# Two of four attention denominators from an exact mask and split products, and a set of reorderings, in an encoder and gated network on eight cores

## The chip, the cores and the metric

One Trainium2 chip, all 8 of its cores. Each core runs the same program on one of eight batch elements; no data passes between cores. The metric is device microseconds of the slowest core, the median of several executions. Before the change: 180.29 us, the median of 3 runs (180.07 to 182.33).

## The reference, cut to what matters

Each batch element is x of T = 1024 tokens by D = 128 features. L = 4 encoder layers with H = 16 heads of DK = 8, then a gated network with hidden width 512:

```python
x = sqrt(D) * layernorm(x) + sinusoidal_embedding          # head
for l in range(4):                                          # encoder
    h = layernorm(x, ln1_s[l], ln1_b[l])
    q, k, v = h @ Wq + bq, h @ Wk + bk, h @ Wv + bv         # 16 heads of 8
    qp, kp = elu(q) + 1, elu(k) + 1
    kv   = einsum('bshd,bshm->bhmd', kp, v)
    ksum = kp.sum(over tokens)                              # one number per feature
    z    = 1 / (einsum('blhd,bhd->blh', qp, ksum) + 1e-6)   # the denominators
    x    = x + einsum('blhd,bhmd,blh->blhm', qp, kv, z) @ Wo + bo
    x    = x + relu(layernorm(x, ln2_s[l], ln2_b[l]) @ W1 + b1) @ W2 + b2
x1 = x_in + layernorm(layernorm(x, lnf_s, lnf_b))           # x_in: the input
h = silu(n @ w1.T * s1) * (n @ w2.T * s2)                   # n = layernorm(x1)
h = gelu(gelu(h @ h1.T * sh1) @ h2.T * sh2)
out = x1 + layernorm(h @ w3.T * s3)
```

## The kernel before, in words

**Layout.** Activations stand transposed, 128 features on the partitions and 1024 tokens in the free dimension. Work goes by four segments of 256 tokens (SEGS; functions take s = 0 to 3) or two tiles of 512 (TILES; t = 0, 1). PSUM has eight banks of 128 x 512.

**Order.** There is no planner. The order of each engine's queue is written out by hand at the end of the file, one block for each of SP (loads and stores), GpSimd, ScalarE, VectorE and TensorE, and every function begins with waits on semaphores. An instruction that waits holds everything behind it on its engine. Function names begin with the engine's (`pe_`, `dve_`, `act_`, `pool_`); `lo`, `folds` and `plus` take the engine as an argument.

**Exact products.** A product of two F32 operands is called four-pass in the text; in the trace it is two instructions. Where a product has to go faster, an operand is split: a high half in type fp32r, rounded by the engine that writes it, and a low half, the full value less the high half. Products of fp32r operands are called one-pass and are one instruction. The subtractions that make low halves are done on VectorE (where the full value comes from PSUM) or on GpSimd (weights, and normalized activations).

**Head.** The input is normalized (`dve_norm0`, L241), transposed on TensorE (`pe_transpose0`), and the embedding is added (`dve_embed`, L248), which gives xc. For each segment ScalarE squares xc (`act_square`, L454), TensorE sums the squares over the features (`pe_var`, L593), ScalarE takes logarithm (`act_ln_var`, L460) and exponential (`act_rstd`, L465), and VectorE multiplies: `dve_hi` (L324) writes the high half, `dve_full` (L331/L334) the full value, `lo` (L341) the low half; `lo` of segments 0 to 2 is GpSimd's, that of segment 3 VectorE's. Later normalizations go the same way.

**Folded weights.** Scales and biases of the layer normalizations are folded into the next layer's weights. `folds` writes a diagonal matrix, `pe_fold` (L581) multiplies it by the weights, in two groups (n = 0 for queries, keys and values, n = 1 for W1) of two halves each, and `dve_fold_add` (L301) adds the bias row `br`. `plus` (L293) adds a unit matrix to the columns for queries and keys of that row, which puts 1 under each exponential. `dve_row_sums` (L308) and `pool_centre` (L521 and L524) take the mean off W2 and Wo. The weights' high halves are ScalarE's, their low halves GpSimd's (`pool_w_lo`, L529); the network's weights fw get theirs in between, ScalarE writing fhi and GpSimd flo (`pool_f_lo`, L545), and VectorE reduces each block of flo to its largest magnitude (`dve_low_max`, L406), which decides at the end of the encoder whether low halves of these weights are needed. For these inputs they are not, as they are -1, 0 and 1.

**Attention of a layer.** Keys and values of a segment come from one-pass products (`pe_kv_hi`, `pe_kv_lo`), queries of a tile from `pe_q_hi` and `pe_q_lo` (L616). `pe_kvsum` (L649) multiplies keys by values, with two columns of ones beside the values, so that column D of the bank KVSUM holds the key sums. `dve_kv_masks` (L365, L366) then writes two matrices: kbc, the block mask of the heads times the key sums, and kvm, the masked key-value sums. For each segment `pe_den` (L658) multiplies kbc by the queries qp, four-pass, which gives the denominators spread over each head's 8 rows. ScalarE takes their logarithm (`act_ln_den`, L490) and the exponential of its negative (`act_rz`, L496), VectorE multiplies by qp (`dve_qz`, L381). Meanwhile `pe_kvt` transposes kvm, `pe_m` multiplies it by Wo, and `dve_kvo` copies the result; `pe_out` (L677) multiplies that by qz and `dve_add_attn` (L386) adds it to xc. The feed-forward part follows: `pe_w1_hi` and `pe_w1_lo` (L699, L700), ReLU on ScalarE with the high half (L502), the low half on VectorE straight from PSUM (`dve_relu_lo`, L393), `pe_w2_tile` and `pe_w2_seg`, `dve_add_ffn` (L399).

**Network.** `pe_network` runs after the encoder: final normalization (`dve_u`, `dve_vf` L793, `dve_x1` L875, `dve_xn`, `dve_xlo` L913), gated products, `dve_gate` (L970) and `gate_lo` (L982, on GpSimd for some blocks and on VectorE for others), two hidden layers (`pe_hidden`, one-pass products of high halves at L918 and of low halves at L923), and the way down. `pool_rsqrt` (L779, L781) takes reciprocal roots of variances on GpSimd.

The functions that the change touches, with what calls them:

Of the kernel before, what the change touches and what calls it, by code (L numbers as in the profile page):

```python
# [16 lines left out]
P = 128  # L17
NT = 512
TILES = T // NT
SEG = 256  # L20
# [49 lines left out]
def encoder_ffn(nc, x, consts, embed, wpack, vecs, brow, fpack, out):  # L70
    with ExitStack() as ctx:
# [38 lines left out]
        xn0 = qp  # L110
        kbc, kvm, kvt = sb("kbc", [P, P], F32, lay), sb("kvm", [P, P], F32, lay), sb("kvt", [P, P], F32, lay)
# [38 lines left out]
        kbc_done, kvm_done, kvt_done, kvo_done = sems("kbc_done kvm_done kvt_done kvo_done")  # L150
        lnden_done, rz_done, qz_done = sems("lnden_done rz_done qz_done")
# [207 lines left out]
        def dve_kv_masks(l):  # L359
# [6 lines left out]
            dve.tensor_tensor(kvm[:, :], bank(KVSUM)[:, 0:D], mask, ALU.mult).then_inc(kvm_done, 1)  # L366

# [111 lines left out]
        def act_q(l, t):  # L479
            act = nc.scalar  # L480
            act.wait_ge(q_mm, TILES * l + t + 1)
            after(act, qz_done, SEGS * (l - 1) + (t + 1) * SPT)
            act.activation(qp[:, tile(t)], bank(Q[t]), ACT.Exp, bias=-1.0).then_inc(expq_done, 1)

# [168 lines left out]
        def pe_den(l, s):  # L653

            pe = nc.tensor
            pe.wait_ge(kbc_done, l + 1)
            pe.wait_ge(qp_done, TILES * l + s // SPT + 1)
            pe.matmul(bank(DEN[s])[:, 0:SEG], kbc[:, :], qp[:, seg(s)], start=True, stop=True).then_inc(den_mm, 1)  # L658
# [356 lines left out]

        def pe_hidden2(t, lo, blocks):
# [123 lines left out]
        def pe_network(lo):  # L1140
# [8 lines left out]
            pe_hidden1(0, lo, range(KB - 1, KB), range(2))  # L1149
            pe_xnt(3)  # L1150
            pe_hidden1(0, lo, range(KB - 1, KB), range(2, 3))
            pe_gated(1, lo, range(2))

            pe_hidden1(0, lo, range(KB - 1, KB), range(3, KB))
            pe_gated(1, lo, range(2, KB))
# [16 lines left out]
        with nc.Block() as block:  # L1172
# [96 lines left out]
            def _(act):  # L1269
# [9 lines left out]
                for l in range(L):  # L1279
# [8 lines left out]
                    act_ln_var(2 * l, 2)  # L1288
                    act_square(2 * l, 3)
# [15 lines left out]
                    if l == 0:  # L1305
                        act_constants()
                    act_w2_hi(l)
                    if l > 0:
                        act_f_hi(f_slots(l - 1)[2:])
                    act_ln_den(l, 0)  # L1310
# [76 lines left out]
            def _(dve):  # L1387
# [16 lines left out]
                dve_aggregate0(3)  # L1404
                dve_norm0(2)
                dve_norm0(3)
                for l in range(L):
# [11 lines left out]
                    else:  # L1419
                        dve_hi(0, 0)  # L1420
                        dve_full(0, 0)
                        dve_embed(2)
                        dve_embed(3)
                        dve_hi(0, 1)
                        dve_full(0, 1)
                    dve_hi(2 * l, 2)
# [6 lines left out]
                    lo(dve, 2 * l, 3)  # L1433
                    if l == 0:
                        dve_fold_add(0, 1)
                    dve_kp(l, 0)
                    dve_kp(l, 1)
                    dve_qp(l, 0)
                    if l == 0:
# [232 lines left out]
```

## Time and profile before

| | before |
|---|---|
| median of 3 runs | 180.29 us (180.07 to 182.33) |
| the profiled execution's own time | 179.94 us |
| its span on the slowest core (core 4) | 178.2 us |
| spans of the 8 cores | 177.4 to 178.2 us |
| mean granted TensorE clock of the cores | 0.993 to 0.998 |
| TensorE matmul (PE) busy | 169.9 us, 95% |
| TensorE weight load (PEld) busy | 144.4 us, 81% |
| VectorE (DVE) busy | 138.9 us, 78% |
| ScalarE (ACT) busy | 128.0 us, 72% |
| GpSimd (POOL) busy | 80.9 us, 45% |

Where the time lies, in us from the span's start, by the view of busy times by stretch:

| stretch | what | us | PE | DVE | ACT | POOL |
|---|---|---|---|---|---|---|
| 0.0 to 12.0 | head | 12.0 | 10.9 | 8.7 | 6.0 | 5.3 |
| 12.0 to 20.5 | layer 0 up to its key-value sums | 8.5 | 7.9 | 6.5 | 5.5 | 2.2 |
| 20.5 to 40.7 | rest of layer 0 | 20.2 | 20.2 | 16.4 | 14.6 | 14.2 |
| 40.7 to 67.6 | layer 1 | 26.9 | 26.7 | 22.7 | 21.2 | 18.4 |
| 67.6 to 95.0 | layer 2 | 27.4 | 27.4 | 24.1 | 21.3 | 16.8 |
| 95.0 to 126.0 | layer 3 | 31.0 | 30.0 | 26.7 | 22.3 | 12.5 |
| 126.0 to 178.2 | network | 52.2 | 46.8 | 33.9 | 37.0 | 11.5 |

How to read it: a profile shows one execution, on its slowest core. Busy times count instructions from start to modelled end, so a TensorE that is busy 95% of the time is not at its peak 95% of the time. "The chain of waits" is followed back from the last instruction, at each step to what released it, or to the instruction before it on its engine; it shows which engine set the end. "A timeline" lists an engine's instructions with start and duration; neighbours of one form are merged, with a count behind an x. In rows, `out<-in` names tiles, `LNNN` the line of the kernel, and brackets the idle time ahead of an instruction and what ended it.

### The profile page before, as it was taken

To read this page: it belongs to the slowest core of one execution; us is meant where nothing else is said; L and a number is where in the kernel's file an instruction comes from. 1 tells how busy PE (TensorE), PEld (TensorE's weight loads), DVE (VectorE), ACT (ScalarE), POOL (GpSimd) and SP (SyncE) were. 2 spreads that over 40 slices of the span, in tenths; PEclk is the share of its full clock that TensorE was granted. 3 is DMA by queue.
4 is the path that set the end of the run, shared out by engine and by line. 5 is a ranking of instruction groups with operands and counts; after the bars stand their busy time and mean duration, and the time that the engine had idled before them with its cause. 6 is when DMAs were issued, how large, how long until landed. Compare 5 with 4: busy or idle time off the path is not lost.

```text
span 178.2 us, 3158 instructions; the slowest of 8 cores (177.4 to 178.2 us)
## 1 busy us (share of the span) xinstructions
PE 169.9 (95%) x988; PEld 144.4 (81%) x988; DVE 138.9 (78%) x352; ACT 128.0 (72%) x321; POOL 80.9 (45%) x111
## 2 busy tenths in 40 slices
PE   7999999999999999999999999999899999999990
PEld 7977878988978989878989866999777668888880
DVE  6875978778888798988798978898899484555473
ACT  3467676795986786887787877657682389999472
POOL 2354265776584777584737653501378220000030
PEclk9999999999999999999999999999999999999999
DMA  4999714000014000000000000000000000000012
GB/s 118 236 300 325 284 34 160 4 0 0 2 10 166 6 0 0 0 6 0 0 0 4 0 0 2 0 4 0 6 0 0 0 0 4 0 0 0 2 44 77
DMA packets 2905, 7.98 MB, mean 45 GB/s; under 512 B 452, under 2 KB 1220, under 8 KB 2760
## 3 DMA queue, kind: packets, MB, share of 16 engines
q1 hardware_dynamic: 2744, 7.75, 14.7%
q8 instruction: 9, 0.15, 0.3%
q14 instruction: 8, 0.07, 0.1%
q10 hardware_dynamic: 144, 0.02, 0.1%
HBM read 7.25 MB, written 0.52 MB: 44 GB/s over the span
## 4 chain that ended last, share of the span: by engine, by line
PE 84%; ACT 5%; DVE 4%; POOL 3%; issue 2%; DVEq 0%; POOLq 0%
PE bank L923 10%; PE bank L918 10%; PE bank L593 8%; PE bank L699 4%; PE bank L649 4%; PE bank L700 4%; PE bank L708 4%; PE bank L551 4%; PE bank L622 4%; PE bank L623 4%; PE bank L624 4%; PE bank L677 4%; PE bank L581 4%; PE bank L658 3%; PE bank L616 2%
## 5 line engine op out<-in xcount | busy, mean ns | idle before, releaser
L341 POOL TENSOR_TENSOR hlo<-hf,hhi 127x256 fp32r<-127x256 f32 x28 | 20.6, 742 | 12.7 <-DVE hf L334 11.8
L529 POOL TENSOR_TENSOR wlo<-wall,whi 128x512 fp32r<-128x512 f32 (+1 forms) x12 | 14.3, 1193 | 14.4 <-ACT whi L439 14.4
L460 ACT ACTIVATE bank<-bank 128x256 f32<-128x256 f32 x32 | 11.7, 365 | 12.4 <-PE bank L593 12.1
L393 DVE SCALAR_TENSOR_TENSOR alo<-bank,ahi 128x512 fp32r<-128x512 f32 x32 | 19.7, 682 | 0.1
L324 DVE TENSOR_TENSOR hhi<-xc,bank 127x256 fp32r<-127x256 f32 x32 | 13.4, 419 | 7.7 <-ACT bank L465 7.4
L593 PE MATMUL bank<-sq,ones 128*128 128x256 f32 x64 | 18.8, 396 | 0.5 <-ACT sq L454 0.4
L502 ACT ACTIVATE ahi<-bank 128x512 fp32r<-128x512 f32 x32 | 16.5, 603 | 3.6 <-PE bank L708 3.6
L699 PE MATMUL bank<-hhi,whi 128*128 128x256 f32 x64 | 17.2, 305 | 0.1
L622 PE MATMUL bank<-ahi,whi 128*128 128x256 f32 (+1 forms) x52 | 16.6, 319 | 0.0
L516 POOL TENSOR_TENSOR sq<-xc 128x256 f32<-128x256 f32 x10 | 6.1, 614 | 21.8 <-DVE xc L399 9.9
L624 PE MATMUL bank<-alo,whi 128*128 128x256 f32 (+1 forms) x52 | 15.9, 306 | 0.0
L623 PE MATMUL bank<-ahi,wlo 128*128 128x256 f32 (+1 forms) x52 | 15.9, 306 | 0.0
L700 PE MATMUL bank<-hhi,wlo 128*128 128x256 f32 x64 | 15.7, 281 | 0.0
L454 ACT ACTIVATE sq<-xc 128x256 f32<-128x256 f32 x26 | 10.5, 415 | 6.8 <-DVE xc L399 2.9
L923 PE MATMUL bank<-alo,fhi 128*128 128x512 f32 (+1 forms) x44 | 14.4, 378 | 0.3 <-POOL alo L982 0.2
L918 PE MATMUL bank<-ahi,fhi 128*128 128x512 f32 (+1 forms) x44 | 14.4, 378 | 0.0
L545 POOL TENSOR_TENSOR flo<-fw,fhi 128x512 fp32r<-128x512 f32 x11 | 13.9, 1278 | 0.0
L699 PEld LDWEIGHTS bank<-hhi,whi 128*128 128x128 f32 x64 | 12.1, 188 | 1.4 <-DVE hf L334 0.8
L593 PEld LDWEIGHTS bank<-sq,ones 128*128 128x128 f32 x64 | 10.3, 189 | 3.6 <-ACT sq L454 2.2
L918 PE MATMUL bank<-ghi,fhi 128*128 128x512 f32 (+1 forms) x36 | 12.8, 370 | 0.0
L923 PE MATMUL bank<-glo,fhi 128*128 128x512 f32 (+1 forms) x36 | 12.7, 367 | 0.0
L465 ACT ACTIVATE bank<-bank 128x256 f32<-128x256 f32 x32 | 11.9, 373 | 0.7
(167 smaller groups left out, 502.9 us busy)
## 6 DMA issues: line engine op xcount, KB each, us to landing
fw<-fpack SPq DMA_DIRECT2D x1, 2816.0 KB, 16.6
wall<-wpack SPq DMA_DIRECT2D x3, 448.0 KB, 3.7
wall<-wpack SPq DMA_DIRECT2D x4, 320.0 KB, 6.4
xt<-x SPq DMA_DIRECT2D x2, 256.0 KB, 4.7
emb<-embed SPq DMA_DIRECT2D x2, 256.0 KB, 5.8
out<-ob SPq DMA_DIRECT2D x4, 128.0 KB, 2.1
wall<-wpack SPq DMA_DIRECT2D x1, 256.0 KB, 7.4
wall<-wpack SPq DMA_DIRECT2D x1, 192.0 KB, 4.7
```

Source lines behind the costliest of these rows:

```text
L341: engine.tensor_tensor(feats(hlo)[:, seg(s)], product, feats(hhi)[:, seg(s)], ALU.subtract).then_inc(lo_done[s], 1)
L393: dve.scalar_tensor_tensor(alo[:, m, tile(t)], bank(4 * t + m), 0.0, ahi[:, m, tile(t)], ALU.max, ALU.subtract).then_inc(rlo_done, 1)
L502: act.activation(ahi[:, m, tile(t)], bank(4 * t + m), ACT.Relu).then_inc(rhi_done, 1)
L529: pool.tensor_tensor(wlo[:, l % 2, cols], wall[:, l % 2, cols], whi[:, l % 2, cols], ALU.subtract).then_inc(done, 1)
L593: pe.matmul(rstd(j, s), ones[:, :], sq[:, seg(s)], start=True, stop=True).then_inc(var_done, 1)
L622: pe.matmul(out_ap, lhi, rhi, start=start, stop=False)
L623: pe.matmul(out_ap, llo, rhi, start=False, stop=False)
L624: return pe.matmul(out_ap, lhi, rlo, start=False, stop=stop)
L699: pe.matmul(o, whi[:, l % 2, w1_cols(m)], hhi[:, seg(s)], start=s % SPT == 0, stop=False)
L700: pe.matmul(o, wlo[:, l % 2, w1_cols(m)], hhi[:, seg(s)], start=False, stop=False)
L918: pe.matmul(out_ap, fhi[:, w], xh, start=start, stop=False)
L923: return pe.matmul(out_ap, fhi[:, w], xl, start=False, stop=stop)
```

## The change

The denominators of segments 2 and 3 are computed another way. Instead of the mask times the key sums (kbc) as one four-pass operand, the queries are multiplied by the key sums (a scalar for each partition) and the mask itself is the operand; it consists of 0 and 1 and loses nothing in fp32r. The product of queries and key sums is split: ScalarE writes its high half into `ahi`, VectorE the low half (product less high half, one instruction of two SBUF tensors and a scalar column) into `alo`, and TensorE adds two one-pass products. Both tiles are free then; they hold the ReLU's halves later in the layer. For this `dve_kv_masks` copies the key sums to SBUF (`ksum`), and the mask is converted once (`maskr`). Segments 0 and 1 keep the four-pass product.

The rest moves instructions within the queues of ScalarE, VectorE and TensorE: squares, a scale's high half, an embedding, row sums, the bias rows, the folds and their additions, reductions of flo, low halves of ReLU, an output scale, `pe_m` in layers 0 to 2 (its place stays ahead of denominator 3; in layer 3 it goes behind), and the last hidden blocks of the network's first tile, whose high and low products now alternate with the second tile's gated ones. Loads, stores and GpSimd's queue are not touched.

```diff
--- before.py
+++ after.py
         emb, qz = sb("emb", [P, T], F32, lay), sb("qz", [P, T], F32, lay)
         xn0 = qp
+        ksum = sb("ksum", [P, 1], F32, lay)
+        maskr = sb("maskr", [P, P], F32R, lay)
         kbc, kvm, kvt = sb("kbc", [P, P], F32, lay), sb("kvm", [P, P], F32, lay), sb("kvt", [P, P], F32, lay)
...
         expk_done, v_done, kp_done, expq_done, qp_done = sems("expk_done v_done kp_done expq_done qp_done")
         kbc_done, kvm_done, kvt_done, kvo_done = sems("kbc_done kvm_done kvt_done kvo_done")
+        ksum_done, mask_set, qkhi_done, qklo_done = sems("ksum_done mask_set qkhi_done qklo_done")
         lnden_done, rz_done, qz_done = sems("lnden_done rz_done qz_done")
...
             dve.tensor_tensor(kbc[:, :], mask, bank(KVSUM)[:, D:D + 1].broadcast_to([P, P]), ALU.mult).then_inc(kbc_done, 1)
             dve.tensor_tensor(kvm[:, :], bank(KVSUM)[:, 0:D], mask, ALU.mult).then_inc(kvm_done, 1)
+            dve.tensor_copy(ksum[:, :], bank(KVSUM)[:, D:D + 1]).then_inc(ksum_done, 1)
+        def exact_den(s):
+            return s >= 2
+        def exact_dens(l, s):
+            return (SEGS - 2) * l + s - 2 + 1
+        def dve_qk_lo(l, s):
+            dve = nc.vector
+            dve.wait_ge(qkhi_done, exact_dens(l, s))
+            dve.scalar_tensor_tensor(alo[:, 0, seg(s)], qp[:, seg(s)], ksum[:, :], ahi[:, 0, seg(s)], ALU.mult, ALU.subtract).then_inc(qklo_done, 1)
         def dve_kvt(l):
...
             after(act, qz_done, SEGS * (l - 1) + (t + 1) * SPT)
             act.activation(qp[:, tile(t)], bank(Q[t]), ACT.Exp, bias=-1.0).then_inc(expq_done, 1)
+        def act_mask():
+            act = nc.scalar
+            act.wait_ge(cst_in, 16)
+            act.activation(maskr[:, :], mask, ACT.Copy).then_inc(mask_set, 1)
+        def act_qk_hi(l, s):
+            act = nc.scalar
+            act.wait_ge(ksum_done, l + 1)
+            act.wait_ge(qp_done, TILES * l + s // SPT + 1)
+            act.activation(ahi[:, 0, seg(s)], qp[:, seg(s)], ACT.Copy, scale=ksum[:, :]).then_inc(qkhi_done, 1)
         def act_ln_den(l, s):
...
         def pe_den(l, s):
             pe = nc.tensor
-            pe.wait_ge(kbc_done, l + 1)
-            pe.wait_ge(qp_done, TILES * l + s // SPT + 1)
-            pe.matmul(bank(DEN[s])[:, 0:SEG], kbc[:, :], qp[:, seg(s)], start=True, stop=True).then_inc(den_mm, 1)
+            if exact_den(s):
+                pe.wait_ge(mask_set, 1)
+                pe.wait_ge(qkhi_done, exact_dens(l, s))
+                pe.matmul(bank(DEN[s])[:, 0:SEG], maskr[:, :], ahi[:, 0, seg(s)], start=True, stop=False)
+                pe.wait_ge(qklo_done, exact_dens(l, s))
+                pe.matmul(bank(DEN[s])[:, 0:SEG], maskr[:, :], alo[:, 0, seg(s)], start=False, stop=True).then_inc(den_mm, 1)
+            else:
+                pe.wait_ge(kbc_done, l + 1)
+                pe.wait_ge(qp_done, TILES * l + s // SPT + 1)
+                pe.matmul(bank(DEN[s])[:, 0:SEG], kbc[:, :], qp[:, seg(s)], start=True, stop=True).then_inc(den_mm, 1)
         def pe_kvt(l):
...
             pe_hidden(t, lo, OH1, ahi, alo, lambda k: (grhi_done[k], t + 1), lambda k: (grlo_done[k], t + 1), h1_mm, ks, blocks, free)
+        def pe_hidden1_last_hi(t, lo, m):
+            w = slice(OH1 + (KB - 1) * HID + m * P, OH1 + (KB - 1) * HID + (m + 1) * P)
+            nc.tensor.wait_ge(grhi_done[KB - 1], t + 1)
+            exact_hi(nc.tensor, bank(4 * t + m), lo, w, ahi[:, KB - 1, tile(t)], False)
+        def pe_hidden1_last_lo(t, m):
+            w = slice(OH1 + (KB - 1) * HID + m * P, OH1 + (KB - 1) * HID + (m + 1) * P)
+            nc.tensor.wait_ge(grlo_done[KB - 1], t + 1)
+            exact_lo(nc.tensor, bank(4 * t + m), w, alo[:, KB - 1, tile(t)], True).then_inc(h1_mm, 1)
         def pe_hidden2(t, lo, blocks):
...
             pe_hidden1(0, lo, range(KB - 1))
             pe_xnt(2)
-            pe_hidden1(0, lo, range(KB - 1, KB), range(2))
+            pe_hidden1_last_hi(0, lo, 0)
+            pe_hidden1_last_lo(0, 0)
             pe_xnt(3)
-            pe_hidden1(0, lo, range(KB - 1, KB), range(2, 3))
-            pe_gated(1, lo, range(2))
-
-            pe_hidden1(0, lo, range(KB - 1, KB), range(3, KB))
-            pe_gated(1, lo, range(2, KB))
+            pe_hidden1_last_hi(0, lo, 1)
+            pe_hidden1_last_lo(0, 1)
+            pe_hidden1_last_hi(0, lo, 2)
+            pe_gated(1, lo, range(0, 1))
+            pe_gated(1, lo, range(1, 2))
+            pe_hidden1_last_lo(0, 2)
+            pe_hidden1_last_hi(0, lo, 3)
+            pe_hidden1_last_lo(0, 3)
+            pe_gated(1, lo, range(2, 3))
+            pe_gated(1, lo, range(3, 4))
             for m in range(KB):
...
                     if l == 0:
                         act_square(0, 2)
-                    act_ln_var(2 * l, 2)
-                    act_square(2 * l, 3)
+                    if l == 0:
+                        act_square(0, 3)
+                        act_ln_var(0, 2)
+                    else:
+                        act_ln_var(2 * l, 2)
+                        act_square(2 * l, 3)
                     act_rstd(2 * l, 2)
...
                     if l == 0:
                         act_constants()
+                        act_mask()
                     act_w2_hi(l)
                     if l > 0:
                         act_f_hi(f_slots(l - 1)[2:])
+                    for s in range(SEGS):
+                        if exact_den(s):
+                            act_qk_hi(l, s)
                     act_ln_den(l, 0)
...
                 dve_aggregate0(2)
                 dve_aggregate0(3)
+                dve_hi(0, 0)
                 dve_norm0(2)
...
                         dve_low_max(old[2:3])
                     else:
-                        dve_hi(0, 0)
+                        dve_embed(2)
                         dve_full(0, 0)
-                        dve_embed(2)
                         dve_embed(3)
                         dve_hi(0, 1)
                         dve_full(0, 1)
+                    if l == 0:
+                        dve_row_sums(0)
                     dve_hi(2 * l, 2)
...
                     dve_hi(2 * l, 3)
                     dve_full(2 * l, 3)
-                    lo(dve, 2 * l, 3)
                     if l == 0:
                         dve_fold_add(0, 1)
+                    lo(dve, 2 * l, 3)
                     dve_kp(l, 0)
                     dve_kp(l, 1)
                     dve_qp(l, 0)
-                    if l == 0:
-                        plus(dve, 1)
-                        dve_row_sums(0)
                     dve_kp(l, 2)
                     dve_kp(l, 3)
                     dve_qp(l, 1)
+                    if l == 0:
+                        plus(dve, 1)
                     dve_kv_masks(l)
-                    if l < L - 1:
-                        dve_fold_add(l + 1, 0)
+                    dve_low_max(new[:1])
+                    dve_qk_lo(l, 2)
                     dve_kvt(l)
-                    dve_low_max(new[:1])
+                    dve_qk_lo(l, 3)
                     dve_qz(l, 0)
...
                     dve_qz(l, 3)
                     dve_add_attn(l, 2)
+                    if l < L - 1:
+                        dve_fold_add(l + 1, 0)
                     dve_add_attn(l, 3)
...
                     else:
                         dve_relu_lo(l, 1, range(1))
+                        dve_relu_lo(l, 1, range(1, 2))
                         dve_add_ffn(l, 0)
-                        dve_relu_lo(l, 1, range(1, 3))
+                        dve_relu_lo(l, 1, range(2, 3))
                         dve_add_ffn(l, 1)
...
                 dve_vf(2)
                 dve_xlo(0)
+                dve_u(2)
                 dve_xlo(1)
-                dve_u(2)
                 dve_vf(3)
...
                     pe_den(l, 1)
                     pe_den(l, 2)
-                    pe_m(l)
+                    if l < L - 1:
+                        pe_m(l)
                     pe_den(l, 3)
+                    if l == L - 1:
+                        pe_m(l)
                     n = 2 * l + 1
+                    if l < L - 1:
+                        pe_fold(l + 1, 1, range(1))
                     pe_out(l, 0)
                     pe_out(l, 1)
                     if l < L - 1:
-                        pe_fold(l + 1, 1, range(1))
+                        pe_fold(l + 1, 1, range(1, 2))
                     pe_out(l, 2)
...
                     pe_var(n, 1)
                     pe_var(n, 2)
-                    if l < L - 1:
-                        pe_fold(l + 1, 1, range(1, 2))
                     if l == L - 1:
```

## Rows read from the trace of the kernel before

**Rows 1.** The page, part 4: the chain that ended last, by engine.

```profile
PE 84%; ACT 5%; DVE 4%; POOL 3%; issue 2%; DVEq 0%; POOLq 0%
```

**Rows 2.** The chain in time, head of layer 0: start us, us, what.

```profile
10.38 0.37 ACT bank L465
...
12.82 0.43 DVE xc L248
...
15.22 0.70 PE bank L593 x2
...
20.46 2.14 PE bank L649 x16
```

**Rows 3.** Timeline, head of layer 0: start us, us, what, [idle <-releaser].

```profile
11.12 1.12 DVE L241 TENSOR_SCALAR qp<-xt,mv,rs 128x128 f32<-128x128 f32 x4 [0.99 <-ACT rs L425]
...
12.15 0.42 DVE L324 TENSOR_TENSOR hhi<-xc,bank 127x256 fp32r<-127x256 f32 x1
...
14.76 0.41 ACT L454 ACTIVATE sq<-xc 128x256 f32<-128x256 f32 x1
...
19.98 0.35 DVE L293 TENSOR_SCALAR br<-br,eye 128x256 f32<-128x256 f32 x1
...
20.25 0.81 DVE L308 TENSOR_REDUCE rsum<-wall 128x5 f32<-128x640 f32 x1
```

**Rows 4.** The chain in time, attention of layer 1.

```profile
47.56 0.24 PE bank L616 x2
...
50.47 0.43 PE bank L658 x2
...
56.66 0.43 PE bank L581 x2
```

**Rows 5.** Timeline of all engines, attention of layer 1.

```profile
50.06 0.28 DVE L366 TENSOR_TENSOR kvm<-bank,cst 128x128 f32<-128x128 f32 x1
...
50.81 2.50 POOL L545 TENSOR_TENSOR flo<-fw,fhi 128x512 fp32r<-128x512 f32 x2
...
50.93 0.37 ACT L490 ACTIVATE bank<-bank 128x256 f32<-128x256 f32 x1 [0.40 <-PE bank L658]
...
51.25 0.67 DVE L406 TENSOR_REDUCE lomax<-flo 128x1 f32<-128x512 f32 x1
...
53.24 0.42 DVE L381 TENSOR_TENSOR qz<-qp,bank 128x256 f32<-128x256 f32 x1 [0.23 <-ACT bank L496]
...
53.58 0.87 DVE L386 SCALAR_TENSOR_TENSOR xc<-bank,cent,xc 128x256 f32<-128x256 f32 x2
...
55.73 0.48 DVE L386 SCALAR_TENSOR_TENSOR xc<-bank,cent,xc 128x256 f32<-128x256 f32 x1 [0.52 <-PE bank L677]
...
56.13 0.41 DVE L324 TENSOR_TENSOR hhi<-xc,bank 127x256 fp32r<-127x256 f32 x1
```

**Rows 6.** Timelines of GpSimd and VectorE, attention of layer 3.

```profile
104.66 1.27 POOL L545 TENSOR_TENSOR flo<-fw,fhi 128x512 fp32r<-128x512 f32 x1
...
107.55 0.87 DVE L386 SCALAR_TENSOR_TENSOR xc<-bank,cent,xc 128x256 f32<-128x256 f32 x2
```

**Rows 7.** Timelines of VectorE and GpSimd in the network, first half of gating.

```profile
134.99 1.13 DVE L982 TENSOR_TENSOR alo<-g,ahi 128x512 fp32r<-128x512 f32 x1
...
137.85 0.69 DVE L982 TENSOR_TENSOR alo<-g,ahi 128x512 fp32r<-128x512 f32 x1
...
134.27 1.31 POOL L982 TENSOR_TENSOR alo<-g,ahi 128x512 fp32r<-128x512 f32 x1
...
135.53 0.65 POOL L779 TENSOR_TENSOR rx<-mv,eps 128x2 f32<-128x2 f32 x1
...
137.53 0.20 POOL L779 TENSOR_TENSOR rx<-mv,eps 128x2 f32<-128x2 f32 x1 [0.58 <-DVE mv L852]
```

**Rows 8.** Groups of VectorE by line and form: xcount | busy us, mean ns.

```profile
L875 DVE SCALAR_TENSOR_TENSOR xt<-u,ru,xt 128x128 f32<-128x128 f32 x4 | 1.2, 342 | 0.0
```

**Rows 9.** Timeline of VectorE, start of the network.

```profile
128.96 0.15 DVE L793 TENSOR_SCALAR rf<-bank 128x2 f32<-128x2 f32 x1
```

## Prediction

> **What bounds the kernel now.** I read the chain of waits first. TensorE holds 84% of it [rows 1], so a stretch gets shorter only where TensorE has less to do or is released earlier. The chain in order of time shows where other engines set the pace: in the head of layer 0 it runs from ScalarE through VectorE and back to ScalarE before TensorE gets its sums of squares [rows 2], and in the attention of each layer TensorE is in the chain but is fed one segment at a time, through logarithm, exponential, product and sum [rows 4, 5]. The timelines of both stretches show what each queue does there [rows 3, 5]. GpSimd is in no chain of the attention, but it is at work in it: in layer 1 with two subtractions that begin at 50.81 and take 2.50 us together [rows 5]; layer 2 has the same pair, layer 3 one of 1.27 [rows 6].
>
> **Denominators.** A four-pass denominator holds TensorE for 0.43 us, a pair of one-pass products for 0.24 [rows 4]. Two segments in four layers save 8 x 0.19 = 1.5 us of TensorE. I count it at nothing: ScalarE's row of logarithms and exponentials, which starts at 50.93 [rows 5], paces the segments, so the time saved becomes waiting for the products.
>
> The price is on the other engines. The copy of the key sums costs VectorE about 0.15 us, as its smallest operations do [rows 9]. Two ScalarE products of 256 columns from SBUF cost about 0.41 each, as the square does [rows 3]; they start when the sums are there (about 50.45 in layer 1) and push the first logarithm to 51.1. That alone is hidden: the later logarithms waited for TensorE anyway, and the exponential that releases the product at 53.24 [rows 5] would move by under 0.1. Without that cover it would cost the 0.2 by which the first logarithm moves.
>
> The two low halves on VectorE read two SBUF tensors each, queries and high half. The form with a scalar column that does so takes 342 ns for 128 columns [rows 8]; with one column more per ns I take 0.48 us for 256, an estimate from that row. How such a form fares beside GpSimd no row of the attention shows, as none there has two SBUF tensors. The nearest rows are in the network [rows 7]. There VectorE's subtraction of two SBUF tensors takes 0.69 us at 137.85, but 1.13 at 134.99, when it is issued into a GpSimd subtraction that runs from 134.27 to 135.58; and the small GpSimd addition behind that takes 0.65 instead of 0.20. I read this as one waiting for the other: VectorE got in at 136.12 - 0.69 = 135.43, some 0.15 before GpSimd's recorded end. The reduction at 51.25, over one SBUF tensor, takes 0.67 us beside GpSimd's subtraction and is no slower for it [rows 5], so I let only two-tensor forms pay. The other way to read these rows is that the two slow down in proportion, by 1.13 / 0.69 = 1.64.
>
> The Trainium skill chooses between the two readings, and speaks against this change: "SBUF — State Buffer", section "Who interferes with whom", says that a VectorE instruction with two SBUF inputs contends with a GpSimd instruction that reads SBUF, that the port pair they share is an exclusive lock, and that whoever comes second is fully blocked, not throttled. By that rule the sum below stands; by proportional slowing it would be that of the second rival. The 0.65 us of GpSimd agrees with the rule.
>
> Layer 1, with waiting: the masks end at 50.34 [rows 5]; copy and moved reduction leave VectorE free for the low half of segment 2 at 50.95. GpSimd's first subtraction holds it until about 51.93, so it ends at 52.41. The copy for the fused weights follows (52.6), and GpSimd's second subtraction takes its turn until about 53.4; then segment 3 runs, to 53.88. TensorE ends denominator 3 at 54.32. ScalarE's queue is in order: logarithm 3 starts at 54.35, the exponential of segment 2 behind it at 54.63. The product that stood at 53.24 comes at 55.03, the sum that stood at 53.58 [rows 5] at 55.37. That is **+1.79**, and all behind it moves along. Layer 2 costs the same. In layer 3 the low half of segment 2 is due at 104.9, is held by the GpSimd operation of 104.66 [rows 6] until 105.78 and ends at 106.26; segment 3 then runs free to 106.87. The output product waits for the fused weights, whose product now stands behind denominator 3: copied at 107.85, first output at 108.6, sum at 108.64 instead of 107.55 [rows 6]: **+1.1**. In layer 0 GpSimd's last weight subtraction should end near 22.3, just before the first low half is due at 22.4: 0.
>
> **Weight fold.** Half of the next layer's fold takes 0.43 us and stands at 56.66 in the chain [rows 4], right ahead of the hidden products, whose operand is ready at 56.13 + 0.41 = 56.54 [rows 5]. The change moves one half ahead of the first output product, where TensorE waits anyway, and the other to the first one's old place. Hidden products start at 56.6 instead of 56.92: **-0.33** in layers 0, 1 and 2. The addition of the folded bias moves into VectorE's wait of 0.52 us ahead of the sum at 55.73 [rows 5]: nothing, and its own half microsecond if that wait were gone.
>
> **Head of layer 0.** The scale of segment 0 is ready at 10.38 + 0.37 = 10.75 [rows 2], yet its high half stands at 12.15, behind normalizations of which the first waits until 11.12 [rows 3]. Put ahead of them it begins in that wait of 0.37 us and costs at most 0.05. The embedding of segment 2 then goes at about 12.3 instead of 12.82 [rows 2], when its transposes allow it. ScalarE squares segment 3 right after segment 2, at 13.4 instead of 14.76 [rows 3]; its sum of squares then waits in TensorE's queue for key products whose operands come by 14.0, and goes at about 14.5 instead of 15.22 [rows 2]. Both scales come 0.7 to 0.85 earlier. The rest comes further down: the query product no longer waits for the folded bias, whose addition goes ahead of a subtraction, and the row sums (0.81 us at 20.25, rows 3) no longer stand ahead of the last keys, for which the key-value sums wait. Those end at 21.3 instead of 20.46 + 2.14 = 22.6 [rows 2]: **-1.3**. The row sums now stand ahead of the high half of segment 2 and fit there if their weights land by 14; each 0.1 later costs 0.1. On SP's queue nothing is moved, on GpSimd's nothing but times.
>
> **Network.** The output scale of segment 2 goes ahead of a subtraction. That subtraction is 0.4 later and TensorE starts 0.15 later, but the small operation at 128.96 [rows 9], from which the chain goes on through GpSimd, is 0.1 earlier: **-0.1**. The reordered last hidden blocks fill one wait and open another: 0, at most 0.1 either way. In the last layer a low half goes ahead of a residual sum and delays it by 0.3, while TensorE still has other blocks to do: 0.
>
> **Sum:** -1.3 - 3 x 0.33 + 2 x 1.79 + 1.1 - 0.1 = **+2.3 us**. The profiled execution took 179.94 us, 0.35 under the median of 180.29; 2.3 more gives 182.2, or 182.6 on the median's level. I take **182.4 us**, 1.2% slower. For the low halves the ends are no cost at all (4.6 us less than this sum, the first rival) and GpSimd keeping its turn over both subtractions, 0.4 us more in each of layers 1 and 2 (183.2).
>
> **Rivals.** First: *the low halves run beside GpSimd unhindered*, as the reduction at 51.25 does. The sum is then -1.3 - 1.0 - 0.1 and +0.1 for layer 3's later fused weights: -2.3, so 178.0, faster. For it: no row has this very form beside GpSimd. Against it: [rows 7]. Chance 0.13. Second: *proportional slowing*. A low half takes 0.48 x 1.64 = 0.8 us, denominator 3 comes 0.5 late in layers 1 to 3: -2.4 + 3 x 0.5 = -0.9, so 179.4. Chance 0.12. Third, clearly slower: *in layer 0 the bias update for layer 1 is caught behind GpSimd*. It takes 0.35 us for 256 columns at 19.98, where a product of 256 columns takes 0.42 [rows 3], so it may use both ports as well. The change puts it right ahead of the masks, at about 20.65, and GpSimd's last weight subtraction begins at about 21.05. If that begins 0.4 earlier, the update waits and the masks come 1.15 late: 183.6, with an upper end above 184. Chance 0.12. Fourth: *the reorderings do nothing*, because loads or other waits take the place of the ones removed: head and folds give 0, layers 1 to 3 cost 4.7: 185.0. Chance 0.03.
>
> **Numbers.** The forecast has 0.60, with 181.3 to 183.6 as its own range. From 178.6 to 184.2 the range adds the second rival, most of the third and the slower edge of the first; it leaves out most of the first, the fourth and some of the third, about 0.18. A measurement of this kernel tells some 2% from no change, so the bounds are 176.7 and 183.9. Faster by more: 0.02, the far side of the first rival. Slower by more: 0.11, from the third, the fourth and the forecast's upper tail. Within: 0.87.
>
> **What would show it.** Right: in layers 1 and 2 the first low half lasts near 1.4 us or starts only after GpSimd's subtraction; the first residual sum of these layers comes some 1.8 us later behind the masks than before; layer 0's key-value sums end near 21.3; no fold stands between the last sum of squares and the hidden products. Wrong: low halves of 0.5 us inside a running GpSimd subtraction would make it the first rival's; key-value sums of layer 0 that end above 22 would break the head, and a high half of segment 0 above 11.1 would say where.

## The result, and the profile after

The changed kernel took 184.55 us, the median of 6 runs (183.06 to 184.87); the kernel before 180.18 beside it. The ratio on record is 1.0186, with a 95% interval of 1.0144 to 1.0228: slower, though whether by over 2% stays open. It is not the quotient of the two medians, which is 1.024. By the ratio the change costs 3.4 us, with an interval of 2.6 to 4.1; by the medians 4.4; +2.1 was forecast. A second series gave 184.24 and 1.0172 (1.0096 to 1.0249). The median lies 0.35 us above the range that was given; the ratio times the forecast's base of 180.29 is 183.6 and lies inside. All medians and ratios here leave out executions in which one half of the chip was disturbed.

The page of the profiled execution (184.75 us): its span, and the chain of waits by engine.

```profile
span 183.0 us, 3187 instructions; the slowest of 8 cores (180.2 to 183.0 us)
...
PE 75%; DVE 13%; DMA 3%; ACT 3%; issue 2%; POOL 2%; DVEq 0%; POOLq 0%; ACTq 0%
```

This is core 0, the slowest. TensorE's share of the chain fell from 84% [rows 1] to 75%, VectorE's rose from 4% to 13%. The cores differ more than before, where all lay between 177.4 and 178.2 us. Span and mean granted clock of four of them:

```profile
core 0: 183.0 us, clock 0.991
core 1: 180.4 us, clock 0.994
core 4: 182.6 us, clock 0.996
core 7: 182.8 us, clock 0.983
```

Core 1 shows what the change does by itself. The chain in time through its attention of layer 1 (start us, us, what):

```profile
46.53 1.80 PE bank L679 x16
...
48.91 0.59 DVE lomax L424
49.51 1.35 DVE alo L384
50.86 0.20 DVE kvt L389
51.06 1.22 DVE alo L384
...
52.33 0.39 PE bank L691
52.71 0.43 PE bank L611 x2
...
55.88 0.96 PE bank L623 x4
...
56.88 0.36 PE bank L736
```

Between the key-value sums (L679) and the second low product (L691) the chain is VectorE's alone, and two low halves (L384) make 2.57 us of it. The fold (L611), which stood behind the sums of squares [rows 4], now stands ahead of the output products. The timeline of the same stretch shows why the low halves are so long:

```profile
49.31 2.68 POOL L575 TENSOR_TENSOR flo<-fw,fhi 128x512 fp32r<-128x512 f32 x2
49.49 1.37 DVE L384 SCALAR_TENSOR_TENSOR alo<-qp,ksum,ahi 128x256 fp32r<-128x256 f32 x1
...
50.91 0.38 PE L691 MATMUL bank<-alo,maskr 128*128 128x256 f32 x1 [0.85 <-DVE alo L384]
50.98 1.29 DVE L384 SCALAR_TENSOR_TENSOR alo<-qp,ksum,ahi 128x256 fp32r<-128x256 f32 x1
...
52.33 0.39 PE L691 MATMUL bank<-alo,maskr 128*128 128x256 f32 x1 [0.60 <-DVE alo L384]
```

GpSimd's pair of subtractions takes 2.68 us instead of 2.50 [rows 5]. The first low half is issued into the first and ends at 50.86, the second is issued into the second; TensorE waits 0.85 and 0.60 us. In layer 0, where GpSimd is idle from 22.07 on, the same form takes its own time, and so does the second low half of layer 3, behind GpSimd's single operation, which held the first. Two views of the same core:

```profile
22.23 0.48 DVE L384 SCALAR_TENSOR_TENSOR alo<-qp,ksum,ahi 128x256 fp32r<-128x256 f32 x1 [0.58 <-ACT ahi L513]
```

```profile
106.09 1.28 POOL L575 TENSOR_TENSOR flo<-fw,fhi 128x512 fp32r<-128x512 f32 x1
106.38 1.27 DVE L384 SCALAR_TENSOR_TENSOR alo<-qp,ksum,ahi 128x256 fp32r<-128x256 f32 x1
107.77 0.47 DVE L384 SCALAR_TENSOR_TENSOR alo<-qp,ksum,ahi 128x256 fp32r<-128x256 f32 x1
```

Cores 0, 4 and 7 are late for another reason as well. ScalarE's first scaling of a fold, on cores 0 and 1:

```profile
6.27 0.40 ACT L451 ACTIVATE fold<-diff,vec 128x127 f32<-128x127 f32 x1 [3.77 <-DMA vec<-vecs]
```

```profile
4.14 0.40 ACT L451 ACTIVATE fold<-diff,vec 128x127 f32<-128x127 f32 x1 [1.64 <-DMA vec<-vecs]
```

On core 0 the vectors landed 2.1 us later, and its last embedding came at 14.26 instead of 13.06; on core 7 it came at 14.23, on core 4 at 15.39. The loads are as before; in the profile before, two cores had the vectors late too, by 1.4 us, and came out 0.6 us later.

And on cores 0 and 7 TensorE's clock fell. Busy times of core 0 by microsecond, around the two waits (busy us and counts of PE, PEld, DVE, ACT, POOL; then the granted clock as a share of full speed, DMA share, GB/s):

```profile
51.00:52.00 1.00, 0.25 (x2) 0.00 (x0) 1.00 (x2) 0.96 (x4) 1.00 (x2) 1.00 0.00 0
52.00:53.00 1.00, 0.81 (x4) 0.60 (x4) 1.00 (x3) 0.47 (x2) 1.00 (x1) 1.00 0.00 0
53.00:54.00 1.00, 0.48 (x2) 0.48 (x3) 1.00 (x4) 0.18 (x1) 0.19 (x1) 0.84 0.35 32
54.00:55.00 1.00, 1.00 (x3) 0.80 (x3) 0.63 (x2) 0.92 (x3) 0.00 (x0) 0.50 0.76 208
...
57.00:58.00 1.00, 1.00 (x5) 0.87 (x5) 0.61 (x3) 0.42 (x1) 0.00 (x0) 0.95 0.04 15
```

After the two stretches of waiting (busy 0.25 and 0.48 us of one) the clock stands at 0.50, the lower of its two levels, 1.2 instead of 2.4 GHz, for some 3.4 us in which TensorE has full work. From the masks to the end of the last attention sum of layer 1 core 0 took 9.10 us and core 1 7.56, so the fall cost 1.5 us; on core 7 it cost as much.

### The profile page after: what moved, and what is told of

It reads as the page before. It is cut to its first block, busy times and chain, and to the rows that moved or that the text cites. A ratio compares the mean times of both kernels' runs of the same rounds, so it can differ in the third digit from the quotient of the medians.

```text
span 183.0 us, 3187 instructions; the slowest of 8 cores (180.2 to 183.0 us)
## 1 busy us (share of the span) xinstructions
PE 170.0 (93%) x988; PEld 144.4 (79%) x988; DVE 146.3 (80%) x364; ACT 131.4 (72%) x330; POOL 81.4 (44%) x111
## 4 chain that ended last, share of the span: by engine, by line
PE 75%; DVE 13%; DMA 3%; ACT 3%; issue 2%; POOL 2%; DVEq 0%; POOLq 0%; ACTq 0%
PE bank L955 9%; PE bank L960 8%; PE bank L623 8%; PE bank L736 5%; PE bank L737 4%; PE bank L679 4%; PE bank L714 4%; PE bank L745 4%; PE bank L652 4%; PE bank L654 4%; PE bank L653 4%; DVE alo L384 4%; PE bank L611 3%; DMA vec<-vecs 3%; PE bank L646 2%
```

## The experiments

Theory 1: a low half with two SBUF operands waits for a running GpSimd subtraction, and that alone makes layers 1 to 3 longer. Theory 2: the reorderings carry the loss. Theory 3: the new work itself does, GpSimd or not.

The steps are best seen between VectorE's own marks, since they leave late loads out: the end of the last embedding, the end of the second mask product (`kvm`), the start of the first attention sum. In us, median of 8 cores:

| stretch | before | after | orders_only | exact_only | short_flo | split_flo | psum_operand |
|---|---|---|---|---|---|---|---|
| layer 0, last embedding to masks | 9.56 | 8.53 | 8.54 | 9.56 | 8.53 | 8.53 | 8.53 |
| masks to first attention sum, layer 0 | 3.24 | 3.43 | 3.24 | 4.09 | 3.43 | 3.43 | 3.82 |
| the same, layer 1 | 3.24 | 4.93 | 3.24 | 4.92 | 3.43 | 3.43 | 4.11 |
| the same, layer 2 | 3.24 | 4.82 | 3.24 | 4.81 | 3.43 | 3.43 | 4.12 |
| the same, layer 3 | 3.24 | 4.28 | 3.30 | 3.99 | 3.50 | 3.51 | 4.38 |
| last attention sum to last feed-forward sum, layer 1 | 14.11 | 13.95 | 13.95 | 14.09 | 13.96 | 13.95 | 13.95 |

The last row goes the same way in layers 0 and 2. In the changed kernel the stretches left out stay within 0.02 us of the kernel before, from the last embedding to the last feed-forward sum of layer 3; from there to VectorE's last operation it takes 0.08 us less (50.32 and 50.40).

**Reorderings without the split denominators (orders_only).**

```diff
-            return s >= 2
+            return False
-                    dve_qk_lo(l, 2)
-                    dve_qk_lo(l, 3)
-                        act_mask()
```

(and the copy of the key sums left out)

> The changed kernel with the four-pass denominators put back in all segments (no key sums in SBUF, no mask conversion, no halves); every reordering stays. Theory 1, the low halves wait for GpSimd's weight subtractions: layers 1 to 3 lose 1.6, 1.5 and 1.0 us less than in the changed kernel, the head keeps its gain of 1.05 and each fold its 0.16, so an undisturbed core has a span near 177.4 - 1.05 - 0.5 = 175.9 us and the time is near 178.6, about 1% under the kernel before; no core shows a mean granted clock under 0.99. Theory 2, the reorderings carry the loss: the time stays above 182.5. Theory 3, the reorderings do nothing: 180.2.

179.04 us, ratio 0.9936 (0.9896 to 0.9975); no core of 80 under a mean clock of 0.99. Theory 2 falls: the reorderings are a gain. This version is faster than both kernels, than the kernel before by 0.6%.

**Split denominators without the reorderings (exact_only).** The new functions and their calls put into the kernel before, with the low halves and the reduction in the places that they have in the change.

> The kernel before with only the two split denominators added (copy of the key sums, converted mask, high halves on ScalarE, low halves on VectorE at the places that they have in the changed kernel); all other orders as before. Theory 1, the low halves wait for GpSimd: layers 1 to 3 lose 1.6, 1.5 and 1.0 us and small copies 0.3 in all, so an undisturbed core goes from 177.4 to about 181.8 us; the time is near 184.5 where no core's clock falls and up to 186.5 where one falls. Theory 2, the reorderings carry the loss: 180 to 181.

187.27 us, ratio 1.0379 (1.0302 to 1.0456): more than expected. The steps of layers 1 and 2 are those of the changed kernel; in layer 0 there is another, as the row sums are late here and GpSimd's weight subtraction meets the second low half:

```profile
23.24 2.75 POOL L559 TENSOR_TENSOR wlo<-wall,whi 128x512 fp32r<-128x512 f32 x2
24.38 0.48 DVE L384 SCALAR_TENSOR_TENSOR alo<-qp,ksum,ahi 128x256 fp32r<-128x256 f32 x1
...
24.98 1.29 DVE L384 SCALAR_TENSOR_TENSOR alo<-qp,ksum,ahi 128x256 fp32r<-128x256 f32 x1
```

So it is not a matter of the network's weights: GpSimd's subtraction of the layer's weights holds it too. In layer 1 of the same core, where VectorE first adds the folded bias, a low half is issued late into GpSimd's subtraction:

```profile
52.19 1.28 POOL L575 TENSOR_TENSOR flo<-fw,fhi 128x512 fp32r<-128x512 f32 x1
```

```profile
52.95 0.80 DVE L384 SCALAR_TENSOR_TENSOR alo<-qp,ksum,ahi 128x256 fp32r<-128x256 f32 x1
```

Issued 0.76 us into the operation it takes 0.80 us, where the one issued 0.18 us in took 1.37; both end 0.28 us behind GpSimd's recorded end. The length follows what is left of GpSimd's operation, as with waiting. 15 of 32 cores had a mean clock under 0.99.

**GpSimd's subtractions cut short (short_flo).**

```diff
-                w = slice(k * NT, (k + 1) * NT)
+                w = slice(k * NT, k * NT + (32 if k in (2, 3, 6, 7, 10) else NT))
```

> The changed kernel, but GpSimd's five weight subtractions that stand in the attention of layers 1 to 3 take only the first 32 of their 512 columns, and VectorE's reductions of these blocks only look at those 32 (that part of the network weights' low halves is left out). All instructions stay in their queues. Theory 1, the low halves wait for GpSimd: without long subtractions each low half takes 0.48 us, as in layer 0, the steps of 1.6, 1.5 and 1.0 shrink to about 0.1 each, an undisturbed core has a span near 176.6 and the time is near 179. Theory 3, the extra work on ScalarE and VectorE itself delays the segments, GpSimd or not: the steps stay above 1 us and the time above 182.5.

179.77 us, ratio 0.9959 (0.9918 to 1.0001). In layer 1:

```profile
49.56 0.46 POOL L575 TENSOR_TENSOR flo<-fw,fhi 128x32 fp32r<-128x32 f32 x2
49.73 0.57 DVE L384 SCALAR_TENSOR_TENSOR alo<-qp,ksum,ahi 128x256 fp32r<-128x256 f32 x1
...
50.43 0.47 DVE L384 SCALAR_TENSOR_TENSOR alo<-qp,ksum,ahi 128x256 fp32r<-128x256 f32 x1
```

The steps go from 4.93 to 3.43. Of the 1.69 us in layer 1, 1.50 are the wait for GpSimd and 0.19 the new work itself; theory 3 holds for the small part alone.

**One operand from PSUM (psum_operand).** VectorE writes the product to the denominator's bank first, ScalarE's high half and VectorE's low half read it there.

```diff
-            dve.scalar_tensor_tensor(alo[:, 0, seg(s)], qp[:, seg(s)], ksum[:, :], ahi[:, 0, seg(s)], ...)
+            dve.tensor_tensor(alo[:, 0, seg(s)], bank(DEN[s])[:, 0:SEG], ahi[:, 0, seg(s)], ALU.subtract)
+            dve.tensor_scalar(bank(DEN[s])[:, 0:SEG], qp[:, seg(s)], ksum[:, :], None, ALU.mult)
```

> The changed kernel with GpSimd's work untouched, but VectorE first writes the product of queries and key sums of segments 2 and 3 to the PSUM banks of their denominators (two more operations of 256 columns), ScalarE copies the high halves from there, and the low half subtracts with one operand from PSUM and one from SBUF; both one-pass products of a segment wait for its low half. Theory 1, only the form with two SBUF tensors waits for GpSimd: low halves take about 0.42 us inside running GpSimd subtractions; the extra products cost 0.5 us of delay in each of four layers, so the steps of layers 1 to 3 become about 0.5, an undisturbed core comes to about 178.2 and the time to about 180.6. Rival, any VectorE operation of this size is held or slowed by a running GpSimd subtraction: the low halves stay at 0.8 to 1.4 us and the time at 184 or more.

183.29 us, ratio 1.0139 (1.0089 to 1.0188), where 180.6 was expected. GpSimd's work is untouched here and runs beside:

```profile
49.98 0.87 DVE L390 TENSOR_SCALAR bank<-qp,ksum 128x256 f32<-128x256 f32 x2
50.35 2.49 POOL L580 TENSOR_TENSOR flo<-fw,fhi 128x512 fp32r<-128x512 f32 x2
...
51.36 0.42 DVE L384 TENSOR_TENSOR alo<-bank,ahi 128x256 fp32r<-128x256 f32 x1
...
51.89 0.42 DVE L384 TENSOR_TENSOR alo<-bank,ahi 128x256 fp32r<-128x256 f32 x1
```

Both low halves lie wholly inside GpSimd's 2.49 us and take 0.42; neither engine is held. The operation is another here, a plain subtraction, which is held as well where both its operands are in SBUF [rows 7]. And the low halves of ReLU are made by the same operation as the held ones, with one operand from PSUM, and on core 1 of the changed kernel one of them is issued into a weight subtraction; their durations (ns min/median/max, first and last start) show that none of the 32 is held:

```profile
89.31 1.03 POOL L559 TENSOR_TENSOR wlo<-wall,whi 128x384 fp32r<-128x384 f32 x1
89.58 1.28 DVE L411 SCALAR_TENSOR_TENSOR alo<-bank,ahi 128x512 fp32r<-128x512 f32 x2
```

```profile
L411 DVE SCALAR_TENSOR_TENSOR alo<-bank,ahi x32: 668/681/692, 31.9 to 122.8; 128x512 fp32r<-128x512 f32 x32
```

So it is the second SBUF operand that waits. As a remedy the product in PSUM is no good: the longer row costs 0.58 us in layer 0, 0.87 where the reduction also stands in it, and 1.14 in layer 3, against 0.5 expected.

**GpSimd's subtractions in four pieces (split_flo).**

```diff
+                step = P if k in (2, 3, 6, 7, 10) else NT
+                for a in range(w.start, w.stop, step):
+                    last = pool.tensor_tensor(flo[:, a:a + step], fw[:, a:a + step], fhi[:, a:a + step], ALU.subtract)
```

> The changed kernel with each of GpSimd's five weight subtractions in the attention of layers 1 to 3 cut into four pieces of 128 columns; all work is done. Theory 1, whoever comes second waits for the operation that runs: a low half is held for one piece of about 0.45 us at most instead of 1.27, so it takes 0.5 to 0.95 us instead of 1.25 to 1.38, the steps of layers 1 to 3 shrink from 1.6, 1.5 and 1.0 to about 0.7, 0.7 and 0.5, an undisturbed core comes to 178.0 us and the time to about 180.6. Rival, the two slow each other in proportion to the time they share: GpSimd's pieces take as long together as the whole or longer, so the low halves stay where they are and the time stays at 183 or more.

180.08 us, ratio 0.9966 (0.9930 to 1.0001), with all the work done. The steps fall to 0.19, not to 0.5 to 0.7. Low halves and ScalarE's row in layer 1, and GpSimd's operations by line (ns min/median/max):

```profile
49.00 0.91 ACT L513 ACTIVATE ahi<-qp,ksum 128x256 fp32r<-128x256 f32 x2
49.37 3.72 POOL L577 TENSOR_TENSOR flo<-fw,fhi 128x128 fp32r<-128x128 f32 x8
49.55 0.56 DVE L384 SCALAR_TENSOR_TENSOR alo<-qp,ksum,ahi 128x256 fp32r<-128x256 f32 x1
49.82 0.36 ACT L520 ACTIVATE bank<-bank 128x256 f32<-128x256 f32 x1
...
50.21 0.37 ACT L526 ACTIVATE bank<-bank 128x256 f32<-128x256 f32 x1
50.23 0.47 DVE L384 SCALAR_TENSOR_TENSOR alo<-qp,ksum,ahi 128x256 fp32r<-128x256 f32 x1
...
50.49 0.65 ACT L520 ACTIVATE bank<-bank 128x256 f32<-128x256 f32 x2
...
51.02 0.39 ACT L526 ACTIVATE bank<-bank 128x256 f32<-128x256 f32 x1
...
51.29 0.41 ACT L520 ACTIVATE bank<-bank 128x256 f32<-128x256 f32 x1
...
51.55 0.70 ACT L526 ACTIVATE bank<-bank 128x256 f32<-128x256 f32 x2
```

```profile
L577 POOL TENSOR_TENSOR flo<-fw,fhi x26: 447/460/1297, 37.8 to 105.0; 128x128 fp32r<-128x128 f32 x20, 128x512 fp32r<-128x512 f32 x6
```

A low half is held for 0.09 us at most on the eight cores: the one here is issued 0.18 us into a piece of 0.46, and ends 0.08 later than it would alone. The pieces behind the low halves wait instead, and eight take 3.72 us. My 0.7 had a low half meet every piece at its start. This also speaks against slowing in proportion: the shared time is no shorter, yet the low halves are.

**Row sums back in their place (sums_back).** orders_only with the row sums, the bias update and the folded-bias addition of layer 0 where they stood before.

> All reorderings with four-pass denominators everywhere, but in layer 0 VectorE's row sums, bias update and folded-bias addition stand at their old places; the earlier high half, embedding and square stay. If the gain of 1.05 us in layer 0 comes from the scales of segments 2 and 3 alone (0.6 us earlier), the stretch from the embeddings to the masks of layer 0 goes from 8.53 to 8.95 us (9.56 in the kernel before) and the time from 179.0 to about 179.4. If the row sums and the addition make no difference, it stays at 8.53; if they make all of it, it goes back to 9.56 and the time to 180.0.

The stretch from the last embedding to the masks of layer 0 is 9.00 us: of the gain of 1.03, 0.56 come from the scales and 0.47 from these three. The time was 180.55, ratio 0.9964 (0.9925 to 1.0002), above the 179.4 expected; the median core lies only 0.4 us above that of orders_only (176.7 and 176.3), so the rest is the slowest core's.

**Fillers in TensorE's waits (fill_wait, fill_again), and the changed kernel once more (after_again).**

```diff
+                if l > 0:
+                    pe.wait_ge(ksum_done, l + 1)
+                    pe_warm_up(3 if s == 2 else 2, KVSUM)
                 pe.wait_ge(qklo_done, exact_dens(l, s))
```

> The changed kernel with filler products on TensorE in layers 1 to 3 between the high and the low product of segments 2 and 3 (three and two four-pass products of 128 columns into the bank of the key-value sums, which nobody reads any more then), so that TensorE works through most of the two waits of 0.86 and 0.60 us. Theory 1, the clock of a core falls to half after those two waits and that makes the slowest core 1 us later than the steps alone: the steps of layers 1 to 3 stay at 1.6, 1.5 and 1.0 us, no core falls in layer 1, an undisturbed core stays at 180.3 us, and the time drops from 184.55 to about 182.8 to 183.3. Rival, the falls have another cause: falls in the profile of layer 1 stay and the time stays at 184.5.

> The changed kernel once more, to count on how many cores the granted clock falls (mean under 0.99 over the span): 6 of 48 so far, against 6 of 344 of the kernel before. If the falls belong to the change, again about 1 core in 8, and the slowest core's excess over the median core stays near 2 us; if they were chance, about 1 in 60 and an excess near 0.8 us as in the kernel before.

> The changed kernel with filler products in TensorE's two waits once more, beside the changed kernel on the same chip. If the waits make the clock fall, the cores under 0.99 are fewer than in the changed kernel (2 of 48 so far) and the median time is 0.5 to 1.5 us lower; if not, as many, and the same time within 0.4 us.

184.23 and 183.93 us with fillers, 184.55 and 184.24 without; the steps stay (4.93 in layer 1). Cores with a mean granted clock under 0.99: 11 of 88 in the changed kernel, 3 of 96 with fillers, 8 of 416 before, 3 of 168 in the two versions without split denominators (orders_only, sums_back). The counts say that most of the falls belong to the waits, and that fillers take most of those away. But the time is 0.3 us lower where at least 1.2 us, and the second time 0.5, were expected, and the runs can't tell 0.3 from nothing. In the changed kernel the slowest core was one with a low clock in 8 of 11 runs, with fillers in 3 of 12; in the two profiles with fillers the slowest core was late by its loads, with its last embedding at 14.63 and 15.62. What part of the slowest core's excess the falls make is not settled.

## Why the prediction was right and where it was wrong

- **Low halves**: right in mechanism and nearly in size. Forecast +1.79, +1.79 and +1.1; measured +1.69, +1.58 and +1.04. The first low half was to last near 1.4 us and lasted 1.37; alone it takes 0.48, the estimate from [rows 8]. The reading of [rows 7] holds for another form and another GpSimd operation. The Trainium skill, "SBUF — State Buffer", section "Who interferes with whom", says that issue order decides who is blocked, and that a VectorE instruction with at most one SBUF input, outside the two-port modes, does not contend with GpSimd. split_flo (a piece of GpSimd's of 0.64 us instead of 0.46 behind a low half) and psum_operand (0.42 us) agree. The first, second and fourth rival fall. The third was not put to the test, and by luck: on core 1 the bias update ran from 20.42 to 20.77, and GpSimd's subtraction began at 20.80.
- **"That alone is hidden"** failed. The new work without GpSimd's hold costs 0.19 us in layers 0 to 2, also in layer 0, for which I had 0. The step that I had wrong is the first logarithm: I moved it by 0.17 us, to 51.1, though two products of 0.41 from 50.45 end at 51.27. In split_flo it starts 0.92 us behind the masks (49.82 and 48.90), where before it started 0.59 behind (50.93 and 50.34): it moved by 0.33. The cover that I named, the logarithms' wait for TensorE, was there, but takes up only part of that. Then it is used up: in split_flo ScalarE's operations follow one another from 49.00 to 52.25 with no gap over 0.03 us, and its row is the bound. So even without GpSimd's hold the split denominators lose: the median core stands at 177.2 us in split_flo and 176.3 in orders_only.
- **Fold**: -0.33 forecast, -0.16 measured in each of three layers. I let the hidden products start at 56.92 before, a time that no row has, and 0.06 us after their operand with the change. The chain before has the first of them at 57.09 (L699, 0.12 us). That is 0.55 us behind the operand (56.54). On core 1 of the changed kernel the operand ended at 56.73 and they started at 56.88, 0.15 behind; but the first of them now holds the chain for 0.36 us instead of 0.12. So 0.40 less 0.24 is gained, 0.16.
- **Head**: -1.3 forecast, -1.03 to the masks and -0.09 to the last embedding measured, -1.12. The high half of segment 0 came at 10.43, in VectorE's wait, and those of segments 2 and 3 0.6 us earlier (14.44 and 15.86 on core 1, where the kernel before had 15.05 and 16.50), not 0.7 to 0.85.
- **Network**: -0.1 forecast, -0.08 measured.
- **The sum**: -1.12 - 3 x 0.16 + 0.19 + 1.69 + 1.58 + 1.04 - 0.08 = +2.8 where I had +2.3. The median core went from 177.90 to 180.75 us, +2.85. That the sum missed by only 0.5 is partly luck: head, folds and high halves came out 0.9 us worse than forecast, the low halves 0.4 better.
- **Left out**: the time is that of the slowest of eight cores, and I moved the sum to the time one to one. The median core's 2.85 us lie inside the interval of the ratio (2.6 to 4.1 us), so the runs need nothing beyond the steps. What there may be beyond them is the slowest core's excess over the median core: on average 1.7 us in 11 runs of the changed kernel and 1.2 in 52 of the kernel before, but also 1.7 in the nine of these that belong to the second series. That the change raises it is not shown. The new waits of 0.85 and 0.60 us follow from my own working; that a core's clock could fall after them I didn't ask.

## What to carry to other kernels

Before an operation of two SBUF operands is put on VectorE, look at what GpSimd does in that very stretch: here 0.48 us became 1.2 to 1.4, and an operand in PSUM, or GpSimd's work in short pieces, took the wait away. When work is moved to an engine on the ground that it waits there anyway, add up how far the work moves that engine's row, and compare it with the length of that wait. And take a gain from a bundle apart: here the reorderings alone are 0.6% faster, the split denominators alone 3.8% slower.

## What the runs showed of the hardware beyond that

- GpSimd is held as well: of its eleven subtractions of the network's weights the two that come behind a low half, the second ones of the pairs in layers 1 and 2, take 1.46 us instead of 1.29, and a piece of 128 columns 0.64 instead of 0.46. By line for the changed kernel's core 1 (ns min/median/max, first and last start), and the timeline of GpSimd in split_flo, the third piece:

```profile
L575 POOL TENSOR_TENSOR flo<-fw,fhi x11: 1272/1288/1464, 37.7 to 106.1; 128x512 fp32r<-128x512 f32 x11
```

```profile
50.38 0.64 POOL L577 TENSOR_TENSOR flo<-fw,fhi 128x128 fp32r<-128x128 f32 x1
```

- A held low half ended 0.28 us after GpSimd's recorded end (50.86 and 50.58; 52.27 and 51.99; 53.75 and 53.47 in exact_only), though it takes 0.48 by itself. Either GpSimd lets go about 0.2 us ahead of its recorded end, or 0.2 us of the low half pass while it is held; the traces don't tell which.
- The clock fell on nearly half of the cores in exact_only (15 of 32) and on 11 of 88 in the changed kernel. exact_only has waits of the same kind in layers 1 to 3, another of 0.60 us in layer 0, and no fold ahead of the first output product; no run takes these apart.
